# A graph network's scan loop: dot products split into one VectorE product per rank and sums on ScalarE

## The chip, the core and the metric

The kernel runs on one core of a Trainium2 chip. The time is what the device needs for one execution, in microseconds (us). Three runs of the kernel before gave 4956.03 to 4963.12 us, median 4957.18. One more execution was recorded by the hardware profiler; its rows are used below.

## The reference

Four graph layers work on 3125 nodes of 128 features and 50000 edges sorted by destination. Only the first layer matters here. It folds the messages of a node one after the other, in the order of its edges, with a non-linear addition (the Moebius addition of hyperbolic geometry):

```python
def mobius_add(x, y):
    x2 = jnp.sum(x * x, axis=-1, keepdims=True)
    y2 = jnp.sum(y * y, axis=-1, keepdims=True)
    xy = jnp.sum(x * y, axis=-1, keepdims=True)
    num = (1.0 + 2.0 * xy + y2) * x + (1.0 - x2) * y
    den = 1.0 + 2.0 * xy + x2 * y2
    return num / jnp.maximum(den, EPS)
```

For each edge, a message is made from the features of its source and of its destination, which takes one dot product of two vectors of 128, and is then added to the running total of the destination. Since the addition isn't associative, a node's messages can't be summed in another order: the layer is a scan.

## The kernel before, in words

The nodes are sorted by degree and laid out as 25 tiles of 128 nodes, one node to a partition. A tile's 128 nodes advance together. The scan goes in **steps**: a step takes five tiles (GROUP = 5) and the next four edges of each of their nodes, called **ranks** (RANKS = 4). So a step has 20 tile-ranks of 128 x 128 numbers. There are 26 steps: step 0 and the last stand alone, the 24 between them run in a hardware loop of 12 iterations with two steps each (j = 1, then j = 0 on VectorE).

Each engine has its own program, and they meet by semaphores:

- **SyncE** loads the slots of a step (which rows to gather, masks), five small DMAs, `load_slots`, each behind a value it must read from HBM first. It may do so once the messages of the step that used the same buffer are done with their slots (`scan_slots_free`). Then it stores the ranks of a step (`store_ranks`, five DMAs). The two alternate on its queue, in this order.
- **GpSimd** gathers the source rows, one indirect DMA for each of the 20 tile-ranks, into one half of `ring0`. It waits for the slots, and at each rank for `scan_free`: the totals two steps earlier are done with that part of the ring. Each rank's gathers have a semaphore of their own, `scan_gathered[j][r]`.
- **VectorE** does the arithmetic. `totals` adds the four ranks of a step to the running sums, one rank after the other, since each needs the one before. `Messages` prepares the next step's coefficients in parts; `between()` puts a part into gaps of the chain of small dependent operations of `totals`. Part 0 is the 20 dot products `c` (line 1165), each a fused multiply and sum of 128 x 128 numbers; parts 1 to 12 are 23 operations on 128 x 20 numbers; part 13 frees the slots. A part is placed at the five gaps of rank 1, then of rank 2, then of rank 3. Rank 0 has none. Part 0 therefore stands at the first gap of rank 1 and waits there for all four ranks' gathers.
- **ScalarE** multiplies, for each rank, three of five tiles of source rows with the factor `r_ba` (line 1117) once VectorE has it (`factor_ready`); VectorE does the other two (line 1277), and at line 1283 waits for ScalarE's (`rows_scaled`). At rank 0 ScalarE first copies the ranks out (line 1107), and at each step it copies five tiles of h for a later step (`copy_h`).

In the rows, L1230 is the first operation of a rank in `totals`, L1246 stands just ahead of the first gap, L1273 makes `r_ba`, L1283 is the small write behind the wait for ScalarE. Tile names: `stage` holds both the ring and the running sums u, `ta` the products, `edge_c` the dot products, `tb` the scaled rows. Everything behind the scan (three attention layers) takes the larger part of the time and is not touched.

Of the kernel before, what the change touches and what calls it, by code (L numbers as in the profile page):

```python
# [24 lines left out]
D = 128  # L25
# [46 lines left out]
def program(nc, a, out):  # L72
# [17 lines left out]
    with ExitStack() as ctx:  # L90
# [933 lines left out]
        r_ab = sb("r_ab", [P, 2, GROUP])  # L1024
        r_v1 = sb("r_v1", [P, 4, GROUP])
        r_v2 = sb("r_v2", [P, 4, GROUP])
        MESSAGE_PARTS = 14
        MESSAGES = 24
        STEP = MESSAGES + RANKS * 26
        scatter(tables[0], TW, (lambda: V.memset(u_all, 0.0), lambda: V.memset(state[:, :], 0.0),  # L1030
# [6 lines left out]
        with nc.Block() as block:  # L1037
# [54 lines left out]
            @block.scalar  # L1092
            def _(act):
                n = act.value_load(counts[0:1, 3:4], min_val=1, max_val=ITEMS // 2 - 2)

                def copy_h(step, j):
                    g = act.value_load(group_row[0:1, bass.ds(step, 1)], min_val=0, max_val=GROUPS - 1)

                    act.wait_ge(scan_slots_free, step + 1)
                    act.sem_inc(scalar_go, 1)  # L1100
                    A.copy(h_copy[:, j, :], flat(h_all[:, :, :])[:, bass.ds(g * (GROUP * D), GROUP * D)]
                           ).then_inc(h_copied, 1)

# [6 lines left out]
                def scale_rows(step, pair, j):  # L1110

                    for r in range(RANKS):
                        act.wait_ge(factor_ready, step * RANKS + (r + 1))
                        if r == 0:
                            copy_ranks(step, pair, j)
                        for k in range(SCAN_VECTOR_TILES, GROUP):
                            ins = A.activation(w_rows[:, k, :], ring0[:, j, r, k, 0:D], ACT.Identity, scale=r_ba[:, k:k + 1])  # L1117
                        ins.then_inc(rows_scaled, 1)

                copy_h(0, 0)  # L1120
                copy_h(1, 1)
                with act.Fori(0, n) as q:
                    for j in range(2):
                        copy_h(q * 2 + (j + 2), j)
                        scale_rows(q * 2 + j, q, j)
                for j in range(2):
                    scale_rows(n * 2 + j, n, j)

            @block.vector
            def _(dve):  # L1130
# [6 lines left out]
                class Messages:  # L1137
# [7 lines left out]
                    def next(self, did):  # L1145
# [6 lines left out]
                        v = lambda k: e_v[:, j, :, k]  # L1152
                        part, self.part = self.part, self.part + 1
                        if part == 0:

                            dve.wait_ge(h_copied, self.pair * 2 + (j + 1))
                            for r in range(RANKS):
                                dve.wait_ge(scan_gathered[j][r], self.pair * (16 * GROUP) + 16 * GROUP)
                        else:
                            did.need(dve, self.mark)  # L1160
                        if part == 0:
                            V.sem_inc(vector_go, 1)
                            for r in range(RANKS):
                                for k in range(GROUP):
                                    dot = V.tensor_tensor_reduce(tmp[:, r, k], src_h[:, r, k], h_copy[:, j, k * D:(k + 1) * D],  # L1165
                                                                 1.0, 0.0, ALU.mult, ALU.add, c[:, r, k:k + 1])
                            did.did(dot)
                        elif part == 1:
                            did.did(V.tensor_scalar(a, c, -2.0, 1.0, ALU.mult, ALU.add))
                            did.did(V.tensor_tensor(den, x2, y2, ALU.mult))  # L1170
                        elif part == 2:
# [10 lines left out]
                        elif part == 6:  # L1182
                            did.did(V.tensor_tensor(alpha_, a, den, ALU.mult))
                            did.did(V.tensor_tensor(beta, t, den, ALU.mult))
                            did.did(V.tensor_tensor(v(0), t, den, ALU.mult))
                        elif part == 7:
                            did.did(V.tensor_tensor(alpha_c, alpha_, c, ALU.mult))
                            did.did(V.tensor_tensor(t2, alpha_, x2, ALU.mult))
                        elif part == 8:
                            did.did(V.tensor_tensor(t, beta, y2, ALU.mult))  # L1190
                            did.did(V.tensor_tensor(t3, beta, c, ALU.mult))
                        elif part == 9:
                            did.did(V.tensor_tensor(v(1), t, alpha_c, ALU.add))
# [12 lines left out]

                def totals(j, g, base, ahead, step):
# [9 lines left out]
                    def between():  # L1217
                        if ahead is not None and ahead.part < MESSAGE_PARTS:
                            ahead.next(did)

                    dve.wait_ge(scan_did, base)
                    m_u, m_st, m_t2 = 0, 0, 0
                    for r in range(RANKS):
# [22 lines left out]
                        if r > 0:  # L1247
                            between()
# [5 lines left out]
                        if r > 0:  # L1254
                            between()
# [6 lines left out]
                        if r > 0:  # L1262
                            between()
                        did.need(dve, m)
                        m = did.did(V.reciprocal(den, den))
                        if r > 0:
                            between()
                        did.need(dve, m)
                        m = did.did(V.tensor_tensor(r_ab[:, :, :], r_nr[:, :, :], spread(den, 1, 2), ALU.mult))
                        if r > 0:  # L1270
                            between()
# [1252 lines left out]
```

## Time and profile before

| what | us |
|---|---|
| median of three runs | 4957.18 |
| the profiled execution, its own time | 4959.89 |
| its span | 4958.1 |
| scan loop, from the first dot product's start to the last operation | 487.1 to 1318.4 |

The page's second part cuts the span into 40 slices of 124 us; a digit is the busy share in tenths. The scan is in slices 4 to 11. There VectorE has 8 of 10 (shares count records, which overlap a little), GpSimd 6, ScalarE 1, TensorE nothing. VectorE's records overlap: one instruction starts before the record of the one before ends, so what an instruction costs is read from start to start and not from its duration.

### The profile page before, as it was taken

The numbers are of one execution on the slowest core, as the hardware profiler recorded it, in microseconds if no ns is written. First come the engines' busy times: TensorE is split into PE (matmuls) and PEld (weight loads), VectorE is DVE, ScalarE is ACT, GpSimd is POOL, SyncE is SP. The second block draws the span as 40 slices with busy tenths as digits, with TensorE's granted clock in tenths as the row PEclk, the third lists the DMA queues.
The fourth block names the chain that finished last, engine by engine and source line by source line (L and its number), as shares of the span: only waits on it lengthen the run. The fifth ranks groups of instructions, "written<-read, shape, count | busy, mean of one in ns | idle before, by whom it ended". The sixth has DMA issues, their size and how long they took to land. (4 is left out here: it accounts for less than half of the span.)

```text
span 4958.1 us, 72083 instructions
## 1 busy us (share of the span) xinstructions
PE 1993.8 (40%) x10841; PEld 1637.2 (33%) x10841; DVE 3388.9 (68%) x12441; ACT 1327.6 (27%) x3455; POOL 2762.2 (56%) x2864
## 2 busy tenths in 40 slices
PE   1000000000034444334444344443597686896883
PEld 1000000000024444223333233332376475575673
DVE  6651888888868888666666666666465566565664
ACT  0210111111123333201111011110265364464562
POOL 1465656666147777057776077774175374472672
PEclk9999999999965555555555655555799898897996
DMA  1011333333124444133333033332265463562661
GB/s 39 21 9 32 46 45 45 45 46 44 13 62 94 94 94 94 34 94 105 105 104 93 31 107 105 105 105 58 92 187 131 121 188 88 166 188 60 189 175 39
DMA packets 458116, 432.56 MB, mean 87 GB/s; under 512 B 285203, under 2 KB 362796, under 8 KB 457427
## 3 DMA queue, kind: packets, MB, share of 16 engines
q0 software_dynamic: 117728, 289.15, 24.5%
q1 hardware_dynamic: 340214, 141.76, 11.8%
q14 instruction: 146, 1.20, 0.1%
q8 instruction: 28, 0.46, 0.0%
HBM read 377.66 MB, written 52.93 MB: 87 GB/s over the span
## 5 line engine op out<-in xcount | busy, mean ns | idle before, releaser
L1669 POOL DMA_INDIRECT rows<-table,sources x1344 | 1296.9, 965 | 845.4 <-issue 395.1
L1717 PE MATMUL ps<-pv,ident 128*128 128x136 f32 (+1 forms) x2688 | 717.3, 447 | 1033.3 <-DVE pv L1818 1032.5
L2214 POOL DMA_INDIRECT rows<-table,sources x768 | 735.2, 957 | 697.4 <-DMA sources<-source_ranks 475.0
L1717 PEld LDWEIGHTS ps<-pv,ident 128*128 128x128 f32 x2688 | 612.6, 326 | 1133.6 <-DVE pv L1818 1133.6
L1087 POOL DMA_INDIRECT stage<-table,slot x520 | 501.5, 964 | 328.8 <-DMA slot<-slots 160.7
L903 PE MATMUL ps<-ident,htile 128*128 128x128 f32 x250 | 50.0, 348 | 1372.5 <-ACT htile L878 1362.3
L903 PEld LDWEIGHTS ps<-ident,htile 128*128 128x128 f32 x250 | 38.2, 181 | 1382.4 <-ACT htile L878 1365.0
L1682 ACT ACTIVATE pv<-dif 128x16 f32<-128x16 f32 x336 | 77.9, 232 | 1389.2 <-DVE dif L1806 1380.0
L1784 DVE TENSOR_TENSOR prod<-rows,stage 128x512 f32<-128x512 f32 x224 | 155.1, 692 | 361.0 <-issue 247.1
L2235 PE MATMUL ps<-stage,query_now 128*128 128x400 f32 x768 | 305.1, 524 | 82.7 <-ACT query_now L2328 82.6
L2411 DVE TENSOR_TENSOR prod<-rows,stage 128x512 f32<-128x512 f32 x192 | 132.9, 692 | 185.9 <-issue 148.6
L1818 DVE TENSOR_TENSOR pv<-rows,pv 128x512 f32<-128x512 f32 x336 | 230.6, 686 | 27.8 <-ACT alpha L1683 19.7
L2337 ACT ACTIVATE pv<-rows,pv 128x128 f32<-128x128 f32 x768 | 245.4, 390 | 6.2
L1117 ACT ACTIVATE tb<-stage,r_ba 128x128 f32<-128x128 f32 x312 | 102.5, 391 | 515.8 <-DVE r_ba L1273 515.8
L2269 PE MATMUL ps<-pv,ident 128*128 128x129 f32 x1536 | 217.0, 287 | 23.3 <-ACT pv L2337 21.6
L2269 PEld LDWEIGHTS ps<-pv,ident 128*128 128x128 f32 x1536 | 198.2, 202 | 27.0 <-DVE acc L2399 17.1
L2235 PEld LDWEIGHTS ps<-stage,query_now 128*128 128x128 f32 x768 | 137.4, 198 | 162.3 <-DVE peak_of L2382 70.8
L1165 DVE CUSTOM_DVE_ANT_0 ta<-stage,h_copy 128x128 f32<-128x128 f32 x520 | 112.8, 286 | 93.6 <-DMA stage<-table,slot 87.4
L2399 DVE SCALAR_TENSOR_TENSOR acc<-acc,alpha,ps 128x129 f32 x192 | 66.7, 348 | 156.0 <-issue 86.4
L2260 PE MATMUL ps<-stage,htile 128*128 128x128 f32 x1152 | 158.1, 289 | 37.1 <-ACT htile L2313 36.3
L2260 PEld LDWEIGHTS ps<-stage,htile 128*128 128x128 f32 x1152 | 141.6, 198 | 89.9 <-ACT htile L2313 70.3
L2260 PEld LDWEIGHTS ps<-stage,h_copy 128*128 128x128 f32 x1248 | 152.6, 192 | 42.7 <-ACT h_copy L2313 24.3
(484 smaller groups left out, 5603.1 us busy)
## 6 DMA issues: line engine op xcount, KB each, us to landing
x_all<-edge_bias SPq DMA_DIRECT2D x192, 400.0 KB
rows<-table,sources POOLq DMA_INDIRECT x2112, 2.8
edge_bias<-stage SPq DMA_DIRECT2D x28, 800.0 KB
table<-stage SPq DMA_DIRECT2D x150, 128.0 KB
sources<-source_ranks SPq DMA_DIRECT2D x528, 2.0 KB
stage<-table,slot POOLq DMA_INDIRECT x520
slot<-slots SPq DMA_DIRECT2D x336, 4.0 KB, 1.7
slot<-slots SPq DMA_DIRECT2D x192, 2.0 KB
```

The source lines that it names most:

```text
L1087: G.indirect_dma_start(out=ring0[:, j, r, k, :], out_offset=None, in_=tables[0], in_offset=bass.IndirectOffsetOnAxis(ap=slot0[:, j, k, r:r ...
L1165: dot = V.tensor_tensor_reduce(tmp[:, r, k], src_h[:, r, k], h_copy[:, j, k * D:(k + 1) * D], 1.0, 0.0, ALU.mult, ALU.add, c[:, r, k:k + 1])
L1669: G.indirect_dma_start(out=rows[:, j, r, 0:table.shape[1]], out_offset=None, in_=table, in_offset=bass.IndirectOffsetOnAxis(ap=sources[:, ...
L1717: mm = nc.tensor.matmul(ps[:, j % 2, 0:W], ident[:, :], pv[:, j, r, 0:W], start=(r == 0), stop=(r == RANKS - 1))
L1784: m_prod = did.did(V.tensor_tensor(prod[:, :, :], row[:, :, 0:D], spread(query, 1, RANKS), ALU.mult))
L1818: V.tensor_tensor(out4[:, :, :, 0:Ch], row[:, :, value0:value0 + D].rearrange("p r (h c) -> p r h c", h=heads), spread(out4[:, :, :, Ch], ...
L2214: G.indirect_dma_start(out=rows[:, j, r, 0:table.shape[1]], out_offset=None, in_=table, in_offset=bass.IndirectOffsetOnAxis(ap=sources[:, ...
L2235: mm = nc.tensor.matmul(ps[:, SCORE_BANK + 2 * (c % 2) + b, 0:HALF_CHUNK], query_now[:, parity, :], keys_T[:, at:at + HALF_CHUNK], start=T ...
L2260: mm = nc.tensor.matmul(ps[:, MIX_BANK, 0:D], flip[g % 4][:, b * P:(b + 1) * P], stage[:, t * W3 + D:t * W3 + 2 * D], start=(t == 0), stop ...
L2269: mm = nc.tensor.matmul(ps[:, SUM_BANK, 0:W], ident[:, :], pv[:, j, r, 0:W], start=(r == 0), stop=(r == RANKS - 1))
L2337: ins = A.activation(pv[:, j, r, 0:D], rows[:, j, r, D:2 * D], ACT.Identity, scale=pv[:, j, r, D:D + 1])
L2411: did.did(V.tensor_tensor(prod[:, :, :], rows[:, k, :, 0:D], spread(stage[:, bass.ds(t * W3 + 2 * D, D)], 1, RANKS), ALU.mult))
```

## The change

The fused dot products go. In their place VectorE multiplies, once for each rank, all five tiles of source rows with the copied h, 128 x 640 numbers, into `ta` (line 1187 of the changed kernel), and signals `products_ready`. ScalarE then reads each of the five 128 x 128 products and sums it along the row with an activation of function Identity that has an accumulated output (line 1129). The small operations, now parts 4 on, wait for all four sums.

The parts are placed by a table, PART_AT, over (rank, gap): products at (0,1), (0,2), (0,4), (1,0); the small operations at (2,0) to (2,3) one part each, (2,4) two; the same at rank 3. The slots are freed by the part at (3,0), no longer by the last. ScalarE's order is a new one: sum 0, scale 0, sums 1 and 2, scale 1, sum 3, scale 2, scale 3. `rows_scaled` now counts sums and scales together, eight to a step, with the wait values in SCALED_AT and SUMMED_AT.

```diff
-        MESSAGE_PARTS = 14
+        MESSAGE_PARTS = 16
+        products_ready = sem("products_ready")
+        SCALAR_STEP = 2 * RANKS
+        SCALED_AT, SUMMED_AT = (2, 5, 7, 8), 6
+        PART_AT = {(0, 1): 1, (0, 2): 1, (0, 4): 1, (1, 0): 1, (2, 4): 2, (3, 4): 2}
+        PART_AT.update({(r, place): 1 for r in (2, 3) for place in range(4)})
...
+                def sum_products(step, r):
+
+                    act.wait_ge(products_ready, step * RANKS + (r + 1))
+                    tmp = flat(ta[:, :, :])[:, r * GROUP * D:(r + 1) * GROUP * D]
+                    for k in range(GROUP):
+                        ins = A.activation(tmp[:, k * D:(k + 1) * D], tmp[:, k * D:(k + 1) * D], ACT.Identity,
+                                           accum_out=e_c[:, r, k:k + 1])
+                    ins.then_inc(rows_scaled, 1)
+
+                def turn(step, pair, j, last=False):
+                    if not last:
+                        sum_products(step + 1, 0)
+                    scale_rows(step, 0, pair, j)
+                    if not last:
+                        sum_products(step + 1, 1)
+                        sum_products(step + 1, 2)
+                    scale_rows(step, 1, pair, j)
+                    if not last:
+                        sum_products(step + 1, 3)
+                    scale_rows(step, 2, pair, j)
+                    scale_rows(step, 3, pair, j)
...
                         if part == 0:
-
                             dve.wait_ge(h_copied, self.pair * 2 + (j + 1))
-                            for r in range(RANKS):
-                                dve.wait_ge(scan_gathered[j][r], self.pair * (16 * GROUP) + 16 * GROUP)
+                        if part < RANKS:
+                            dve.wait_ge(scan_gathered[j][part], self.pair * (16 * GROUP) + 16 * GROUP)
+                            V.sem_inc(vector_go, 1)
+                            V.tensor_tensor(tmp[:, part], src_h[:, part], h_copy[:, j, :].rearrange("p (k d) -> p k d", k=GROUP),
+                                            ALU.mult).then_inc(products_ready, 1)
+                            return
+                        part -= RANKS - 1
+                        if part == 1:
...
+                                dve.wait_ge(rows_scaled, self.pair * (2 * SCALAR_STEP)
+                                            + ((j - 1) * SCALAR_STEP + RANKS + SUMMED_AT))
...
-                            for r in range(RANKS):
-                                for k in range(GROUP):
-                                    dot = V.tensor_tensor_reduce(tmp[:, r, k], src_h[:, r, k], h_copy[:, j, k * D:(k + 1) * D],
-                                                                 1.0, 0.0, ALU.mult, ALU.add, c[:, r, k:k + 1])
-                            did.did(dot)
...
                         elif part == 7:
                             did.did(V.tensor_tensor(alpha_c, alpha_, c, ALU.mult))
                             did.did(V.tensor_tensor(t2, alpha_, x2, ALU.mult))
+                            V.memset(step_mark[:, 0:1], 0.0).then_inc(scan_slots_free, 1)
...
-                        elif part == 13:
-
-                            V.memset(e_t3[:, 0, 0:1], 0.0).then_inc(scan_slots_free, 1)
...
-                        dve.wait_ge(rows_scaled, step * RANKS + (r + 1))
+                        dve.wait_ge(rows_scaled, step * SCALAR_STEP + (RANKS + (r + 1 if ahead is None else SCALED_AT[r])))
```

On VectorE, rank 0 of `totals` had no foreign work. These are the operations from L1276 (L1246 before), with the products of the next step among them (`ta<-stage,h_copy`); some rows are left out.

```order
+L1276 TENSOR_TENSOR r_xy<-r_hu,edge_al 128x5 [waits scan_did]
+L1279 TENSOR_SCALAR r_om<-r_om 128x5 [waits scan_did]
...
+L1282 TENSOR_TENSOR edge_v<-r_xy,r_ts 128x5
+L1187 TENSOR_TENSOR ta<-stage,h_copy 128x640 [waits h_copied,scan_gathered1_0]
+L1285 SCALAR_TENSOR_TENSOR r_den<-edge_v,r_om 128x5 [waits scan_did]
...
+L1289 TENSOR_SCALAR r_den<-r_den 128x5 [waits scan_did]
+L1187 TENSOR_TENSOR ta<-stage,h_copy 128x640 [waits scan_gathered1_1]
+L1292 RECIPROCAL r_den<-r_den 128x5 [waits scan_did]
+L1295 TENSOR_TENSOR r_ab<-r_nr,r_den 128x10 [waits scan_did]
+L1187 TENSOR_TENSOR ta<-stage,h_copy 128x640 [waits scan_gathered1_2]
+L1298 TENSOR_TENSOR r_ba<-r_ab,edge_al 128x5 [waits scan_did]
```

Three products thus stand ahead of rank 0's factor `r_ba`, each behind one rank's gathers. Rank 1 had the 20 dot products at its first gap, each as two instructions:

```order
-L1246 TENSOR_TENSOR r_xy<-r_hu,edge_al 128x5 [waits scan_did]
-L1165 ISA ta,edge_c<-stage,h_copy 128x128 [waits scan_gathered1_2,scan_gathered1_3,scan_gathered1_1,h_copied,scan_gathered1_0]
-L1165 ISA edge_c 128x1
...
-L1250 TENSOR_SCALAR r_om<-r_om 128x5 [waits scan_did]
```

Now that gap holds the fourth product alone, and the first small operation stands at rank 2's first gap, with a wait for ScalarE:

```order
+L1276 TENSOR_TENSOR r_xy<-r_hu,edge_al 128x5 [waits scan_did]
+L1187 TENSOR_TENSOR ta<-stage,h_copy 128x640 [waits scan_gathered1_3]
+L1279 TENSOR_SCALAR r_om<-r_om 128x5 [waits scan_did]
...
+L1276 TENSOR_TENSOR r_xy<-r_hu,edge_al 128x5 [waits scan_did]
+L1201 TENSOR_SCALAR edge_a<-edge_c 128x20 [waits rows_scaled]
```

So the wait for the last rank's gathers stays at the same gap, and a wait for ScalarE comes behind it, one rank later.

ScalarE's turn of one step in the changed kernel (before, it held only the lines of `rank_out` and of `tb`; registers are left out):

```order
+L1129 ACTIVATE ta,edge_c<-ta 128x128 [waits products_ready]
+L1129 ACTIVATE ta,edge_c<-ta 128x128 x4
+L1112 COPY rank_out<-stage 128x20 [waits ranks_stored1,factor_ready]
+L1121 ACTIVATE tb<-stage,r_ba 128x128 x3
...
+L1129 ACTIVATE ta,edge_c<-ta 128x128 [waits products_ready]
+L1129 ACTIVATE ta,edge_c<-ta 128x128 x4
...
+L1129 ACTIVATE ta,edge_c<-ta 128x128 [waits products_ready]
+L1129 ACTIVATE ta,edge_c<-ta 128x128 x4
+L1121 ACTIVATE tb<-stage,r_ba 128x128 [waits factor_ready]
+L1121 ACTIVATE tb<-stage,r_ba 128x128 x2
```

A sum of a product now stands ahead of each of the first two scalings, in a queue that works in order.

## Rows read from the trace of the kernel before

**Rows 1.** The page's head: the span of the profiled execution.
```profile
span 4958.1 us, 72083 instructions
```

**Rows 2.** Who waited for whom from 560 to 1200 us: total, times, longest.
```profile
ACT tb L1117 <- DVE r_ba L1273: 395.9, 60, 12.1
POOL stage L1087 <- DMA slot<-slots: 124.1, 20, 8.3
```

**Rows 3.** Timeline of VectorE, starts of ranks: start, duration, instruction, idle before.
```profile
790.36 0.17 DVE L1230 TENSOR_TENSOR r_t<-state,edge_ac 128x10 f32<-128x10 f32 x1 [5.73 <-issue]
796.28 0.16 DVE L1230 TENSOR_TENSOR r_t<-state,edge_ac 128x10 f32<-128x10 f32 x1
806.56 0.16 DVE L1230 TENSOR_TENSOR r_t<-state,edge_ac 128x10 f32<-128x10 f32 x1
812.67 0.20 DVE L1230 TENSOR_TENSOR r_t<-state,edge_ac 128x10 f32<-128x10 f32 x1
819.42 0.17 DVE L1230 TENSOR_TENSOR r_t<-state,edge_ac 128x10 f32<-128x10 f32 x1
854.04 0.17 DVE L1230 TENSOR_TENSOR r_t<-state,edge_ac 128x10 f32<-128x10 f32 x1 [5.67 <-issue]
```

**Rows 4.** The same view: the dot products of that step, and what follows.
```profile
798.60 0.29 DVE L1165 CUSTOM_DVE_ANT_0 ta<-stage,h_copy 128x128 f32<-128x128 f32 x1 [0.32 <-issue]
...
802.85 0.16 DVE L1250 TENSOR_SCALAR r_om<-r_om 128x5 f32<-128x5 f32 x1
```

**Rows 5.** The same view: a rank of the last step, without any part between.
```profile
1301.56 0.16 DVE L1230 TENSOR_TENSOR r_t<-state,edge_ac 128x10 f32<-128x10 f32 x1
1301.63 0.82 DVE L1233 TENSOR_TENSOR tb<-stage 128x640 f32<-128x640 f32 x1
1302.37 0.15 DVE L1236 TENSOR_TENSOR state<-r_t 128x5 f32 x1
...
1303.66 0.16 DVE L1253 TENSOR_TENSOR edge_v<-r_xy,r_ts 128x5 f32<-128x5 f32 x1
1303.85 0.17 DVE L1257 SCALAR_TENSOR_TENSOR r_den<-edge_v,r_om 128x5 f32<-128x5 f32 x1
...
1304.69 0.17 DVE L1273 TENSOR_TENSOR r_ba<-r_ab,edge_al 128x5 f32<-128x5 f32 x1
...
1307.04 0.16 DVE L1230 TENSOR_TENSOR r_t<-state,edge_ac 128x10 f32<-128x10 f32 x1
```

**Rows 6.** The same view, the scan's start.
```profile
487.07 0.29 DVE L1165 CUSTOM_DVE_ANT_0 ta<-stage,h_copy 128x128 f32<-128x128 f32 x1 [73.62 <-DMA stage<-table,slot]
...
513.22 0.29 DVE L1165 CUSTOM_DVE_ANT_0 ta<-stage,h_copy 128x128 f32<-128x128 f32 x1 [9.27 <-DMA stage<-table,slot]
...
535.56 0.17 DVE L1230 TENSOR_TENSOR r_t<-state,edge_ac 128x10 f32<-128x10 f32 x1 [2.24 <-issue]
```

**Rows 7.** Timeline of ScalarE: scaling in the scan; row sums just behind the scan.
```profile
804.41 0.99 ACT L1117 ACTIVATE tb<-stage,r_ba 128x128 f32<-128x128 f32 x3 [9.25 <-DVE r_ba L1273]
...
1326.56 0.29 ACT L1328 ACTIVATE tb<-stage 128x128 f32<-128x128 f32 x1
1326.76 0.19 ACT L1328 ACTIVATION_READ_ACCUMULATOR tb<-stage 128x1 f32 x1
1326.85 0.29 ACT L1328 ACTIVATE tb<-stage 128x128 f32<-128x128 f32 x1
```

**Rows 8.** SyncE's queue: its wait for freed slots in the whole scan.
```profile
SPq L1044 <- DVE edge_t L1204: 73.8, 17, 30.1
```

**Rows 9.** Timeline of SyncE's queue: start, time from first to last DMA.
```profile
818.85 11.33 SPq L1047 DMA_DIRECT2D slot<-slots  x5
...
849.19 11.15 SPq L1047 DMA_DIRECT2D slot<-slots  x5
```

**Rows 10.** Timeline of GpSimd: the first and the last gather of one step.
```profile
832.91 0.94 POOL L1087 DMA_INDIRECT stage<-table,slot  x1 [7.94 <-DMA slot<-slots]
...
857.38 0.94 POOL L1087 DMA_INDIRECT stage<-table,slot  x1 [0.30 <-issue]
```

More of the change, by code:

```diff
@@ L1108, in copy_ranks, with scale_rows @@
                            ).then_inc(ranks_copied, 1)
-                def scale_rows(step, pair, j):
-                    for r in range(RANKS):
[L1113 to L1118, printed above, removed]
+                def scale_rows(step, r, pair, j):
+                    act.wait_ge(factor_ready, step * RANKS + (r + 1))
+                    if r == 0:
+                        copy_ranks(step, pair, j)
+                    for k in range(SCAN_VECTOR_TILES, GROUP):
+                        ins = A.activation(w_rows[:, k, :], ring0[:, j, r, k, 0:D], ACT.Identity, scale=r_ba[:, k:k + 1])
+                    ins.then_inc(rows_scaled, 1)
[5 more added lines that the diff above has]
+                                           accum_out=e_c[:, r, k:k + 1])
+                    ins.then_inc(rows_scaled, 1)
+                def turn(step, pair, j, last=False):
[10 more added lines that the diff above has]
+                    scale_rows(step, 3, pair, j)
                 copy_h(0, 0)
                 copy_h(1, 1)
+                for r in range(RANKS):
+                    sum_products(0, r)
                 with act.Fori(0, n) as q:
@@ L1124, in _ @@
                         copy_h(q * 2 + (j + 2), j)
-                        scale_rows(q * 2 + j, q, j)
+                        turn(q * 2 + j, q, j)
                 for j in range(2):
-                    scale_rows(n * 2 + j, n, j)
+                    turn(n * 2 + j, n, j, last=(j == 1))
             @block.vector
@@ L1156, in next @@
                             dve.wait_ge(h_copied, self.pair * 2 + (j + 1))
-                            for r in range(RANKS):
-                                dve.wait_ge(scan_gathered[j][r], self.pair * (16 * GROUP) + 16 * GROUP)
+                        if part < RANKS:
[6 more added lines that the diff above has]
+                        if part == 1:
+                            if isinstance(self.pair, int) and self.pair * 2 + j == 0:
+                                dve.wait_ge(rows_scaled, RANKS)
+                            else:
+                                dve.wait_ge(rows_scaled, self.pair * (2 * SCALAR_STEP)
+                                            + ((j - 1) * SCALAR_STEP + RANKS + SUMMED_AT))
                         else:
                             did.need(dve, self.mark)
-                        if part == 0:
+                        if part == 1:
                             V.sem_inc(vector_go, 1)
-                            for r in range(RANKS):
-                                for k in range(GROUP):
-                                    dot = V.tensor_tensor_reduce(tmp[:, r, k], src_h[:, r, k], h_copy[:, j, k * D:(k + 1) * D],
-                                                                 1.0, 0.0, ALU.mult, ALU.add, c[:, r, k:k + 1])
-                            did.did(dot)
-                        elif part == 1:
                             did.did(V.tensor_scalar(a, c, -2.0, 1.0, ALU.mult, ALU.add))
@@ L1215, in totals, with between @@
                     ts, om, hu, xy, den, ba = (t[:, :] for t in (r_ts, r_om, r_hu, r_xy, r_den, r_ba))
-                    def between():
-                        if ahead is not None and ahead.part < MESSAGE_PARTS:
-                            ahead.next(did)
+                    def between(r, place):
+                        if ahead is not None:
+                            for _ in range(PART_AT.get((r, place), 0)):
+                                ahead.next(did)
                     dve.wait_ge(scan_did, base)
@@ L1246, in totals @@
                         m = did.did(V.tensor_tensor(xy, hu, al, ALU.mult))
-                        if r > 0:
-                            between()
+                        between(r, 0)
                         did.need(dve, m_o)
@@ L1253, in totals @@
                         m = did.did(V.tensor_tensor(v[:, 2], xy, ts, ALU.add))
-                        if r > 0:
-                            between()
+                        between(r, 1)
                         did.need(dve, m)
@@ L1261, in totals @@
                         m = did.did(V.tensor_scalar(den, den, EPS_BALL, None, ALU.max))
-                        if r > 0:
-                            between()
+                        between(r, 2)
                         did.need(dve, m)
                         m = did.did(V.reciprocal(den, den))
-                        if r > 0:
-                            between()
+                        between(r, 3)
                         did.need(dve, m)
                         m = did.did(V.tensor_tensor(r_ab[:, :, :], r_nr[:, :, :], spread(den, 1, 2), ALU.mult))
-                        if r > 0:
-                            between()
+                        between(r, 4)
                         did.need(dve, m)
```

## Prediction

> **What bounds the scan now.** I read the slices first: in the scan VectorE is busiest, but busy shares don't say whether it is waited for. So the waits came next. ScalarE waited 395.9 us for VectorE's factor and GpSimd 124.1 us for loaded slots, in a window of 640 us [rows 2]; two engines with slack. Then VectorE's own timeline, by the starts of its ranks. One step takes 5.92 + 10.28 + 6.11 + 6.75 = 29.06 us (790.36 to 819.42), and the next, which ends with the loop's jump, 34.62 us to 854.04, of which 5.67 are idle at the jump [rows 3]. That makes 63.68 us for a pair. Inside a step nothing is idle but gaps of a tenth or two. VectorE bounds the loop by its own instructions.
>
> A second chain stands close behind. SyncE's queue alternates five slot loads and five rank stores without end: from 818.85 to 849.19 one round took 30.34 us [rows 9]. Its wait for freed slots is 73.8 us in 17 waits, of which 30.1 are one wait at the start [rows 8]; the other 43.7 us, over 24 rounds, are 1.8 us a round, 3.6 a pair. Behind the slots come the gathers: 20 of them took 24.47 us from first to last start, 1.29 us each (25.7 us with the last) [rows 10]. So the loop can't go below about 63.7 - 3.6 = 60.1 us for a pair, whatever VectorE saves.
>
> **The change, part by part.**
>
> Removed: 20 dot products. By their records each would be 0.29 us and a read; but they overlap. From 798.60 to the next operation at 802.85 they took 4.25 us, 0.21 each, and 0.32 us of idle time stood ahead, in which the engine handled five waits [rows 4]. Sum 4.57 us a step.
>
> Added on VectorE: four products of 128 x 640. The trace has the same shape in the same engine with both operands in the same memory: L1233 started at 1301.63, the next instruction at 1302.37, so 0.74 us [rows 5]. Four make 2.96 us. Each has a gather wait and a small register operation of its own. The five waits of before cost 0.32 together; from nothing up to 0.32 for each of four, I take 0.1 for all, because three of the products stand where VectorE waits for its own result anyway.
>
> Moved on VectorE: 23 small operations and the freeing write. They cost the same wherever they are. What changes is what they cover. In a rank without parts, each gap shows: 1303.66 to 1303.85 is 0.19 us where an independent operation follows after 0.08, so 0.11 idle, and four such gaps make the 0.5 us by which a bare rank (1301.56 to 1307.04, 5.48 us) exceeds its instructions [rows 5]. Before, parts stood in 14 gaps; now in 14 as well (three in rank 0, one in rank 1, five each in ranks 2 and 3). No gain and no loss. Two gaps hold two parts, the second depending on the first: 2 x 0.11 = 0.2 us. The new wait for the sums at rank 2: 0.05 if they are ready.
>
> Sum for a step: -4.57 + 2.96 + 0.1 + 0.2 + 0.05 = -1.26 us. Bounds: if the waits cost nothing and the products cover better than the small operations did (0.5 us, one rank's gaps), -1.9; if each product has the full 0.32, -0.1. I take -1.3.
>
> On ScalarE: 20 activations with accumulator a step. In the trace the same shape with an accumulator starts every 0.29 us (1326.56, 1326.85), the read hidden in between [rows 7]: 1.47 us for one rank's sums, 5.9 us a step, in an engine that idles 9.25 us ahead of one scaling alone [rows 7]. But its queue works in order, so place matters, and I place it by a bare rank: the factor comes 1304.69 - 1301.56 = 3.13 us behind the rank's start [rows 5]. Rank 0 is some 0.3 us longer at its start than a bare rank (5.92 against 5.48, the rest is the copy of the ranks). Its product 0 stands behind L1253, 2.10 us in [rows 5], so it starts at about 2.4 and ends at 3.2; ScalarE sums until 4.9 with its latency; the factor comes at 3.13 + 0.3 + 3 x 0.74 = 5.6. Not late. Its scaling takes 0.99 us and the copy 0.1 [rows 7], done at 6.8. Sums 1 and 2 run to 9.8; rank 1's factor comes at 7.8 (length of rank 0: 5.92 + 2.2 - 0.35) + 0.74 + 3.1 = 11.6. Scaled at 12.7, sum 3 at 14.3. Rank 2 starts at 7.8 + 6.2 = 14.0 and reaches its first gap 1.9 us later at 15.9. The sums are ready by 1.6 us. That cover is gone if a sum takes over 0.6 us for each tile.
>
> Slots: freed at rank 3's first gap, not at its fourth. That moves SyncE's start but not its rounds. Gathers: rank 0's are now needed 2.4 us into the step, and the last rank's at 7.8 + 1.9 = 9.7 where it was 798.60 - 790.36 = 8.24 [rows 3, 4]. The gathers of ranks 0 to 2 are done 6.4 us apart, 24.47/19 x 5 each [rows 10], so the last decides, as before. The loop's jump, 5.67 us, stays.
>
> Start and end: step 0 waits at 513.22 for step 1's last gathers and ends at 535.56 [rows 6]. The gathers don't change. Behind that wait stood 4.25 us of dots, now 0.74, and 0.3 of the above: -3.2 us. The first dots at 487.07 [rows 6] also come off, hidden by that same wait. The last step has no part: 0.
>
> In all: 24 steps x -1.3 = -31.2, start -3.2, together -34.4. SyncE: a pair would be 63.7 - 2.6 = 61.1, 1.0 above its limit of 60.1. One round varies by more than that, so some waits for gathers will come; I add 1 us. Result: -33.4. The profiled execution took 4959.9 us by itself, 1.8 beyond its span [rows 1]; its time would be 4926.5. It is 2.7 above the median of the runs, 4957.2, to which the prediction refers: 4957.2 - 33.4 = 4923.8, rounded to 4924.
>
> **The rivals.**
>
> *SyncE takes the bound.* For: 3.6 us of slack for a pair, of which I spend 2.6. If a round grows by 0.5 us, as slots are loaded beside more traffic in less time, the bound is 61.1, my own forecast; with 1 us more a round it is 62.1, the gain 1.6 x 12 + 3.2 = 22 us, time 4935. Against: its rounds don't depend on anything VectorE does.
>
> *The order of ScalarE costs half.* Rank 0's scaling is behind a sum, and VectorE waits at L1308 for it. If signals between the engines add 0.3 us at each of ranks 0 and 1, 0.6 us a step are lost: 24 x 0.7 + 3 = 20 us gained, 4937. For: two new crossings a rank. Against: 0.7 and 1.8 us of cover by the sum above.
>
> *Slower: ScalarE can't hold the pace.* Two sums stand between scale 0 (done at 6.8) and scale 1's factor (11.6), ten tiles in 4.8 us; and one between product 0 (3.2) and rank 0's factor (5.6), five in 2.4. From 0.48 us a tile VectorE stalls at both, by 15 us per us of excess. At 0.57 the gain of 1.3 is used up. At 0.66 (an activation at 0.39, a read at 0.19 and a gap between) 2.7 - 1.3 = 1.4 us a step are lost, 24 x 1.4 - 3 = 31: 4988. For: the accumulator's read is an instruction of its own. Against: 0.29 from start to start in rows 7, with no wait inside a rank's five.
>
> *More than the sum.* If the products cover gaps better than I count (-1.9 a step), VectorE would pass SyncE's limit: 12 x 3.6 + 3.2 = 46, time 4911.
>
> **How the numbers follow.** A measurement of this kernel tells 0.2%, 10 us, from no change: 4947 to 4967 is "same". Chances: my forecast and what lies around it (4915 to 4931) 0.62; SyncE 0.10; ScalarE's order at half 0.10; more than the sum 0.08; no effect for a reason I don't see, with the small end of the bounds (-0.1 a step, 4952) 0.05; slower 0.05. Faster is then 0.62 + 0.10 + 0.10 + 0.08 = 0.90, less 0.02 of the half cases that fall short: 0.88; same 0.07; slower 0.05. The range takes in the best case and the half cases: 4908 to 4940.
>
> **What would show it.** A step of 27.8 us between starts of the first operation of a rank 0 (29.06 now), pairs of about 61. Ranks of about 7.8, 6.2, 6.4 and 7.4 us. The row of products: 104 of them, 0.74 us from start to start. The row of sums: 520 activations, 0.29 us apart. No idle time of VectorE ahead of the first small operation. SyncE's wait for slots down from 43.7 to some 15 us. I am wrong if ranks 0 and 1 show idle time for `tb`, if VectorE waits for gathers in most pairs, or if a step is above 28.5 us with no wait in it.

## The result, and the profile after

The changed kernel took 4930.67 us (median of 5 runs, 4927.15 to 4934.94) against 4957.18 before (median of 5). The ratio is 0.9943, 95% interval 0.9929 to 0.9958: 26.5 us faster by the medians. The forecast was 4924, range 4908 to 4940. Run again as a control beside new runs of the kernel before, the same kernel took 4922.53 (ratio 0.9931, 0.9914 to 0.9947).

The page of the profiled execution has a shorter span, and a new group on ScalarE:

```profile
span 4925.4 us, 72275 instructions
...
L1129 ACT ACTIVATE ta<-ta 128x128 f32<-128x128 f32 x520 | 152.4, 294 | 202.6 <-DVE ta L1187 202.6
```

VectorE's timeline, starts of ranks (start, duration, instruction, idle before), L1260 being what L1230 was; it answers to [rows 3]:

```profile
836.49 0.17 DVE L1260 TENSOR_TENSOR r_t<-state,edge_ac 128x10 f32<-128x10 f32 x1 [5.02 <-issue]
844.39 0.16 DVE L1260 TENSOR_TENSOR r_t<-state,edge_ac 128x10 f32<-128x10 f32 x1
850.80 0.19 DVE L1260 TENSOR_TENSOR r_t<-state,edge_ac 128x10 f32<-128x10 f32 x1
857.55 0.16 DVE L1260 TENSOR_TENSOR r_t<-state,edge_ac 128x10 f32<-128x10 f32 x1
864.23 0.17 DVE L1260 TENSOR_TENSOR r_t<-state,edge_ac 128x10 f32<-128x10 f32 x1
896.81 0.17 DVE L1260 TENSOR_TENSOR r_t<-state,edge_ac 128x10 f32<-128x10 f32 x1 [5.00 <-issue]
```

Ranks of 7.90, 6.41, 6.75 and 6.68 us: a step of 27.74 where it was 29.06, and a pair of 60.32 where it was 63.68 [rows 3]. The products and the gaps around them, the answer to [rows 4, 5], from the same view:

```profile
838.76 0.16 DVE L1282 TENSOR_TENSOR edge_v<-r_xy,r_ts 128x5 f32<-128x5 f32 x1
839.06 0.83 DVE L1187 TENSOR_TENSOR ta<-stage,h_copy 128x640 f32<-128x640 f32 x1
839.80 0.23 DVE L1285 SCALAR_TENSOR_TENSOR r_den<-edge_v,r_om 128x5 f32<-128x5 f32 x1
...
846.33 0.83 DVE L1187 TENSOR_TENSOR ta<-stage,h_copy 128x640 f32<-128x640 f32 x1
847.07 0.16 DVE L1279 TENSOR_SCALAR r_om<-r_om 128x5 f32<-128x5 f32 x1
```

A product costs 0.74 us from start to start. The first starts 0.30 us behind the start of its predecessor, where a small independent operation follows after 0.08: 0.22 us idle, at the place where it waits for h and for the gathers. The fourth starts 0.10 behind its own, L1276 at 846.23. And ScalarE beside it (start, time of the row, instruction, idle before):

```profile
840.82 0.29 ACT L1129 ACTIVATE ta<-ta 128x128 f32<-128x128 f32 x1
841.11 0.29 ACT L1129 ACTIVATE ta<-ta 128x128 f32<-128x128 f32 x1
...
842.20 0.22 ACT L1112 COPY rank_out<-stage 128x20 int32<-128x20 int32 x1 [0.71 <-DVE r_ba L1298]
...
848.63 0.99 ACT L1121 ACTIVATE tb<-stage,r_ba 128x128 f32<-128x128 f32 x3 [2.40 <-DVE r_ba L1298]
```

The sums start every 0.29 us. ScalarE is 0.71 us early for rank 0's factor and 2.40 early for rank 1's: it is never waited for. Of VectorE's waits from 560 to 1160 us (total, times, longest) this one is for another engine or a DMA:

```profile
DVE ta L1187 <- DMA stage<-table,slot: 3.0, 3, 1.8
```

and of SyncE's queue, in the same columns, these are the two in the scan, to be read beside [rows 8]:

```profile
SPq L1049 <- DVE step_mark L1221: 39.5, 11, 26.9
SPq L1057 <- ACT rank_out L1112: 26.2, 7, 11.5
```

SyncE now waits for freed slots less (39.5 us for 73.8, the 26.9 at the start included), but more often for the copied ranks, as it gets to its stores earlier. Of those 26.2 us, 21.9 are two waits behind its last slot load, where nothing waits for SyncE any more.

### The profile page after: what moved, and what is told of

Same layout as the page of the kernel before. It is cut to its first block and busy times, and to the rows that moved or that the text cites. A ratio compares the mean times of both kernels' runs of the same rounds, so it can differ in the third digit from the quotient of the medians.

```text
span 4925.4 us, 72275 instructions
## 1 busy us (share of the span) xinstructions
PE 1995.4 (41%) x10841; PEld 1639.4 (33%) x10841; DVE 3361.1 (68%) x11505; ACT 1482.4 (30%) x4495; POOL 2780.8 (56%) x2864
## 5 line engine op out<-in xcount | busy, mean ns | idle before, releaser
L1092 POOL DMA_INDIRECT stage<-table,slot x520 | 519.2, 998 | 277.4 <-issue 152.2
L1129 ACT ACTIVATE ta<-ta 128x128 f32<-128x128 f32 x520 | 152.4, 294 | 202.6 <-DVE ta L1187 202.6
L2285 PEld LDWEIGHTS ps<-stage,h_copy 128*128 128x128 f32 x1248 | 155.0, 195 | 44.7 <-ACT h_copy L2338 26.2
```

What stands on the lines that cost most here:

```text
L1092: G.indirect_dma_start(out=ring0[:, j, r, k, :], out_offset=None, in_=tables[0], in_offset=bass.IndirectOffsetOnAxis(ap=slot0[:, j, k, r:r ...
L1129: ins = A.activation(tmp[:, k * D:(k + 1) * D], tmp[:, k * D:(k + 1) * D], ACT.Identity, accum_out=e_c[:, r, k:k + 1])
L2285: mm = nc.tensor.matmul(ps[:, MIX_BANK, 0:D], flip[g % 4][:, b * P:(b + 1) * P], stage[:, t * W3 + D:t * W3 + 2 * D], start=(t == 0), stop ...
```

## How the loop is measured in what follows

A whole run's time moves by some 10 us from execution to execution, so the experiments are read mainly by one stretch of the profile: from the start of step 1 to the start of step 25 (the **24 steps**), and by the scan's end, the start of the first operation behind it. For the kernel before, first profile, step 1 starts at 535.56 [rows 6]; step 25 and the scan's end are

```profile
1295.83 0.17 DVE L1230 TENSOR_TENSOR r_t<-state,edge_ac 128x10 f32<-128x10 f32 x1 [0.94 <-DVE state L1291]
...
1318.70 3.49 DVE L1315 TENSOR_TENSOR ta<-h_all,state 128x3200 f32<-128x3200 f32 x1 [0.33 <-PEq L1037]
```

For the changed kernel the three rows are

```profile
533.72 0.17 DVE L1260 TENSOR_TENSOR r_t<-state,edge_ac 128x10 f32<-128x10 f32 x1 [2.23 <-issue]
...
1258.83 0.17 DVE L1260 TENSOR_TENSOR r_t<-state,edge_ac 128x10 f32<-128x10 f32 x1 [0.94 <-DVE state L1316]
...
1281.70 3.49 DVE L1340 TENSOR_TENSOR ta<-h_all,state 128x3200 f32<-128x3200 f32 x1 [0.33 <-PEq L1042]
```

which makes 760.27 and 725.11 us, and an end 37.0 us earlier. That is more than the 26.5 us between the medians. The first experiments ask why.

## The experiments

**The changed kernel again, and the kernel before again.** No edit.

> The changed kernel once more, unchanged, as the control for the others. Its first profile has the scan end (start of the first operation behind it) at 1281.7 us where the kernel before had 1318.7: 37.0 us earlier; but its span is only 32.7 us shorter and the medians 26.5 us apart. If what is lost behind the scan is chance (DMA jitter of the later layers), the scan end comes out within 2 us of 1281.7 again while the span moves by some us; if the change costs something behind the scan, span and scan end keep the same distance, 3643.7 us, against 3639.4 before.

Measured: median 4922.53, scan end 1278.46, span 4920.4, so 3641.9 us behind the scan (3643.7 in the first profile, 3639.4 in that of before). The second profile:

```profile
533.05 0.17 DVE L1260 TENSOR_TENSOR r_t<-state,edge_ac 128x10 f32<-128x10 f32 x1 [2.24 <-issue]
...
1255.58 0.17 DVE L1260 TENSOR_TENSOR r_t<-state,edge_ac 128x10 f32<-128x10 f32 x1 [0.94 <-DVE state L1316]
```

722.53 us for the 24 steps, with no wait for gathers at all. The end came 3.2 us from the first one, a little more than I allowed.

> The kernel before, unchanged, for a second profile. In the first its 24 steps took 760.3 us, with 62.4 us idle at the loop's jumps and 4.5 us of waits for gathers. With only the slots freed earlier they took 752.8 us, with 58.8 and none. If that 7.5 us is the early release, this profile shows 758 to 762 us and waits for gathers again; if it is chance from run to run, it comes out anywhere from 752 to 762, and the jumps' idle time moves by some us.

Measured: span 4949.7, scan end 1310.83. The second profile of the kernel before:

```profile
534.11 0.17 DVE L1230 TENSOR_TENSOR r_t<-state,edge_ac 128x10 f32<-128x10 f32 x1 [2.24 <-issue]
...
1287.96 0.17 DVE L1230 TENSOR_TENSOR r_t<-state,edge_ac 128x10 f32<-128x10 f32 x1 [0.94 <-DVE state L1291]
```

753.85 us, 6.4 less than in the first, without an edit. The idle time where the loop jumps back is 3.6 less (56.6 us in 11 jumps for 60.2; the 62.4 of the expectation has 2.24 more, which stand ahead of step 1) and the waits for gathers are 3.5 less (1.0 for 4.5). Together that is all of it. So the first profile of before, on which the prediction stands, was the slower one of the two. Taken over two profiles each, the 24 steps went from 753.9 to 760.3 down to 722.5 to 725.1: 29 to 38 us, 33 between the means. Behind the scan both profiles of before have the shortest rest, 3639.4 and 3638.9 us, and the two of the changed kernel 3643.7 and 3641.9. But the kernel before with one write moved (below) has 3642.3 and 3644.8 there, with the same code behind the scan as before. So 3 us of the scan's gain may be lost behind it or may be chance; these profiles don't decide it.

**The fused dot products at the new places.** VectorE keeps them, five for a rank; ScalarE makes one tiny copy instead of a rank's sums, so that the waits stay.

```diff
-    V.tensor_tensor(tmp[:, part], src_h[:, part], h_copy[...], ALU.mult).then_inc(products_ready, 1)
+    for k in range(GROUP):
+        dot = V.tensor_tensor_reduce(tmp[:, part, k], src_h[:, part, k], h_copy[:, j, k * D:(k + 1) * D],
+                                     1.0, 0.0, ALU.mult, ALU.add, c[:, part, k:k + 1])
+    dot.then_inc(products_ready, 1)
...
-    for k in range(GROUP):
-        ins = A.activation(tmp[...], tmp[...], ACT.Identity, accum_out=e_c[:, r, k:k + 1])
+    ins = A.copy(no_sum[:, r:r + 1], onesf[:, 0:1])
```

> The changed kernel with the old fused dot products on VectorE, five for a rank at the four new places; ScalarE does one tiny copy in place of each rank's sums, so all waits stay. Theory: the gain is the shorter work of VectorE (20 fused dots at 0.21 us against four products at 0.74). Then a step is back at 29.0 us where it is 27.7, a pair about 63, and the scan ends at 1281.7 + 24 x 1.3 = 1313 us. Rival: the gain came from the new places and the earlier release of slots; then the scan ends near 1285.

Measured: median 4958.25, ratio 0.9999 (0.999 to 1.0009). Scan end 1311.77, 24 steps 756.62 us:

```profile
531.89 0.17 DVE L1261 TENSOR_TENSOR r_t<-state,edge_ac 128x10 f32<-128x10 f32 x1 [2.23 <-issue]
...
1288.51 0.17 DVE L1261 TENSOR_TENSOR r_t<-state,edge_ac 128x10 f32<-128x10 f32 x1 [0.94 <-DVE state L1317]
```

Median ranks of 8.94, 6.66, 6.64 and 6.98 us, together 29.2. The whole gain is gone with the old operation, at the new places and with the early release. The gain comes with the exchange of the operation, not with the places; the rival falls.

**Every sum twice.** ScalarE first computes each sum into a spare place, then as before (before the first pass it waits for its own last work, without which the spare place would be written twice at once).

```diff
+    act.wait_ge(rows_scaled, ...)
+    for k in range(GROUP):
+        A.activation(flat(ta[:, :, :])[:, RG * D + k * D:RG * D + (k + 1) * D], tmp[:, k * D:(k + 1) * D],
+                     ACT.Identity, accum_out=e_c2[:, r, k:k + 1])
     for k in range(GROUP):
         ins = A.activation(tmp[...], tmp[...], ACT.Identity, accum_out=e_c[:, r, k:k + 1])
```

> Each sum on ScalarE is computed twice, the first time into a spare place, so a rank's sums take 2.9 us and not 1.47. Theory (the prediction's threshold of 0.48 us a tile): ScalarE is then late in rank 0 by about 0.8 us and in rank 1 by 0.5, a step gets 1.3 us longer, the scan ends at 1281.7 + 31 = 1313 us, and VectorE shows idle time ahead of the small write behind the scaling. Rival: ScalarE's slack is larger than the sum says, the scan ends below 1285.

Measured: one run of 4951.74, scan end 1309.03, 24 steps 753.35 us. The rows of VectorE at the wait behind the scaling, ranks 0 to 2 of one step:

```profile
792.93 0.06 DVE L1317 MEMSET r_hu<- 128x1 f32 x1 [0.75 <-ACT tb L1122]
799.93 0.06 DVE L1317 MEMSET r_hu<- 128x1 f32 x1 [0.57 <-ACT tb L1122]
806.63 0.06 DVE L1317 MEMSET r_hu<- 128x1 f32 x1
```

0.75 us lost in rank 0 and 0.57 in rank 1, where 0.8 and 0.5 were worked out; 32.5 us in 48 waits over the 24 steps. The prediction's thresholds hold from this side: at 0.58 us a tile the change gains nothing over the second profile of before (753.35 against 753.85).

**The slots freed late.** The freeing write stands behind the last part, 1.7 us later.

```diff
                         elif part == 7:
...
-                            V.memset(step_mark[:, 0:1], 0.0).then_inc(scan_slots_free, 1)
...
                         elif part == 12:
                             did.did(V.tensor_scalar(e_m1[:, j], v(3), 1.0, None, ALU.add))
+                            V.memset(step_mark[:, 0:1], 0.0).then_inc(scan_slots_free, 1)
```

> The changed kernel, but the slots are freed behind the last part of a step, 1.7 us later than at rank 3's first gap. Theory: SyncE and the gathers are now close behind VectorE, so part of the 1.7 us comes back as waits for gathers ahead of the fourth product, and the scan ends 5 to 15 us later, 1287 to 1297. Rival: SyncE's slack covers it, the scan ends at 1282 and the waits for gathers stay at 3 to 4 us in all.

Measured: one run of 4934.81, scan end 1290.14, 24 steps 734.18. VectorE's waits in this kernel, 560 to 1200 us:

```profile
DVE r_t L1260 <- issue: 57.8, 10, 6.6
DVE ta L1187 <- DMA stage<-table,slot: 8.7, 8, 1.7
```

Over the 24 steps the waits for gathers are 9.9 us (4.0 and 0 in the two profiles of the changed kernel), and the idle time at the jumps also grew, to 63.8 us in the 11 jumps (58.4 and 59.1). So it was run once more.

> The changed kernel with the late release, for a second profile and timed. Its first took 734.2 us for 24 steps against 725.1 and 722.5 of the changed kernel, of which 6 us are waits for gathers and 5 us idle at the jumps. If both come from the late release, 732 to 736 us again and a median 8 to 12 us above the changed kernel's (4931 to 4937); if the jumps are chance, about 729.

Measured: 731.83 us, scan end 1287.86; 9.5 us of waits for gathers in the 24 steps and 62.3 us at the jumps. Median 4929.14, ratio 0.9946 (0.9929 to 0.9962), where I had expected 4931 to 4937. The stretch repeats: 732 to 734 against 722.5 to 725.1, so this kernel takes 7 to 12 us more, with 5 to 10 more in waits for gathers and 3 to 5 more at the jumps (why the jumps grew is not shown). In the run's time it isn't seen: the ratio's interval overlaps those of the changed kernel, and its median lies between the two of that kernel, 4922.53 and 4930.67.

**The early release alone**, in the kernel before.

```diff
                         elif part == 10:
...
                             did.did(V.tensor_tensor(t, beta, v(1), ALU.mult))
+                            V.memset(step_mark[:, 0:1], 0.0).then_inc(scan_slots_free, 1)
...
-                            V.memset(e_t3[:, 0, 0:1], 0.0).then_inc(scan_slots_free, 1)
+                            pass
```

> The kernel before with one part of the change alone: the slots are freed at rank 3's first gap (behind the two operations of part 10) and not at its fourth. Theory: VectorE's own instructions bound that kernel, so only its waits for gathers inside the loop (4.5 us in the profile) can go; the scan ends between 1314 and 1319 us (1318.7 before). Rival: SyncE's chain took part in the bound, and the earlier start brings 10 us or more.

Measured: one run of 4954.48, 24 steps 752.79, scan end 1310.44, outside what the theory allowed. The theory compared with the slow first profile. Repeated:

> The kernel before with the early release alone, for a second profile and timed. If the release is worth 7 us, the 24 steps take 751 to 754 us again and the median is 5 to 9 us below before, ratio 0.998 to 0.999; if chance, the steps come nearer to 757 and the ratio to 1.000.

Measured: 752.78 us, median 4953.76, ratio 0.9998 (0.9989 to 1.0008). Beside 753.85 in the second profile of before, the release is worth 1 us there: the waits for gathers, 1.0 us, are gone. Nothing more. The same edit that is free in the slower kernel costs 7 to 12 us when it is taken away from the faster one.

**More work for SyncE.** One more read of a value from HBM in every slot load of the changed kernel.

```diff
                     sp.sem_inc(sync_go, 1)
+                    sp.value_load(step_items[bass.ds(step, 1), 0:1], min_val=0, max_val=ITEMS - 1)
```

> The changed kernel with one more read of a value from HBM in each of SyncE's slot loads, some 1.7 us a step. In the changed kernel's second profile SyncE waited about 35 us in 12 pairs (18 for freed slots, 17 for the ranks, start and end left out), 2.9 a pair, so its own work is 57.3 of 60.2 us. Theory: with 3.4 more it needs 60.7 and passes VectorE; waits for gathers appear and the 24 steps take 6 to 15 us longer than 722.5. Rival (the prediction's limit of 60.1 us a pair): SyncE is already at its limit, and the steps take 35 to 40 us longer.

Measured: one run of 4947.77, 24 steps 748.76 us, 26.2 more than 722.53. VectorE's waits for gathers are at 26.9 us over the 24 steps; in the window of 560 to 1200 us:

```profile
DVE ta L1188 <- DMA stage<-table,slot: 23.2, 16, 3.1
```

The 26.2 us lie between the two forecasts, and the trace says why. The first row below is all that SyncE waits in its loop here, 545 to 1235 us. The next two are the same window of the control, and the last is the control from 1200 to 1290 us, behind its last slot load:

```profile
SPq L1049 <- DVE step_mark L1222: 1.2, 2, 0.8
...
SPq L1057 <- ACT rank_out L1112: 17.4, 4, 13.2
SPq L1049 <- DVE step_mark L1221: 14.5, 7, 3.1
...
SPq L1057 <- ACT rank_out L1112: 24.3, 2, 13.2
```

With the extra read SyncE has no slack left. From its fourth slot load (531.93) to its last (1222.34) are 11 pairs; less 1.2 us of waits they are 62.7 us each. VectorE's pairs take the same 62.7 in the mean of the first 11; only the last, which has no jump, is shorter. SyncE is the bound here. The base of my expectation was wrong: the 13.2 us that I counted as slack stand behind the last slot load (1194.72), where nothing waits for SyncE. The control's loads run from 529.01 to 1194.72 with 18.7 us of waits, which is 58.8 us of work a pair and not 57.3. The extra read adds 3.9 a pair where I had 3.4.

**A version that beats both.** First only two small operations that need no sum move from rank 2 to the empty gaps of rank 1:

```diff
+        PART_AT = {..., (1, 1): 1, (1, 2): 1, ...}
...
+                        if part == RANKS:
+                            self.mark = did.did(V.tensor_tensor(den, x2, y2, ALU.mult))
+                            return
+                        if part == RANKS + 1:
+                            self.mark = did.did(V.tensor_scalar(t, x2, -1.0, None, ALU.add))
+                            return
```

> The changed kernel; the two small operations that need no sum (x2*y2 and x2-1) move from rank 2 to the empty second and third gaps of rank 1. Theory: they cost the same there but cover 0.1 us of waiting each, so rank 1 grows by less than 0.1 and rank 2 shrinks by 0.2: 24 x 0.2 = 5 us, the 24 steps take 717 to 720 us where they took 722.5 and 725.1. Rival: rank 2 has other waits of its own, no change.

Measured: one run of 4917.61, 24 steps 719.28 us, scan end 1274.35. Median rank 2 of 6.31 us for 6.74, rank 1 6.36 for 6.30: 0.37 a step, twice what was expected. That would be 8.9 us; 5.1 us of waits for gathers took part of it back, against none in the control.

Then the last operation is freed of the one ahead of it:

```diff
-                        else:
+                        elif part != 12:
                             did.need(dve, self.mark)
...
-    did.did(V.tensor_scalar(e_m1[:, j], v(3), 1.0, None, ALU.add))
+    did.did(V.scalar_tensor_tensor(out=e_m1[:, j], in0=t2, scalar=1.0, in1=t, op0=ALU.add, op1=ALU.add))
```

> As the one before, and the last small operation is computed from the same two inputs as the one ahead of it, (t2 + 1) + t, so that it no longer waits for it. Theory: another 0.1 us in rank 3's last gap, together 0.3 us a step: the 24 steps take 715 to 718 us, the scan ends near 1272 to 1275, and the time is 5 to 8 us below the changed kernel's 4922 to 4931, about 0.8% below the kernel before. Rival: the places behind fill up with gather waits, as SyncE is close, and the scan ends at 1278 as before.

Measured: median 4915.48 (4907.85 to 4917.95, 5 runs), ratio 0.9913 (0.9899 to 0.9927). All five runs are below all nine of the changed kernel, but the two kernels weren't run side by side, and this interval overlaps that of the changed kernel's second set (0.9914 to 0.9947). Scan end 1273.27:

```profile
531.97 0.17 DVE L1264 TENSOR_TENSOR r_t<-state,edge_ac 128x10 f32<-128x10 f32 x1 [2.21 <-issue]
...
1250.39 0.17 DVE L1264 TENSOR_TENSOR r_t<-state,edge_ac 128x10 f32<-128x10 f32 x1 [0.94 <-DVE state L1320]
```

718.42 us. Rank 3's median fell from 6.72 to 6.57, which is 3.6 us over 24 steps, of which 0.9 arrived: waits for gathers are at 7.2 us. Against the control VectorE saved 11.6 us by its own work (the table below), the 24 steps are 4.1 shorter, and 7.2 went into waits for gathers. By these single profiles, more than half of what VectorE saves beyond the changed kernel is lost there.

## Why the prediction was right, point by point

This table takes the 24 steps apart. "Own" is VectorE's time for a step when the idle time at the 11 jumps, the waits for gathers and the 0.9 us ahead of step 25 are taken off. SyncE's work is the time for a pair between its fourth and its last slot load, less its waits there.

| profile | 24 steps, us | jumps | gathers | own, a step | SyncE's work, a pair |
|---|---|---|---|---|---|
| before, first | 760.27 | 60.2 | 4.5 | 28.94 | 59.9 |
| before, second | 753.85 | 56.6 | 1.0 | 28.97 | 58.7 |
| changed, first | 725.11 | 58.4 | 4.0 | 27.57 | 59.7 |
| changed, second | 722.53 | 59.1 | 0 | 27.60 | 58.8 |
| more work for SyncE | 748.76 | 59.6 | 26.9 | 27.55 | 62.7 |
| tighter | 718.42 | 59.4 | 7.2 | 27.12 | 59.2 |

- **VectorE bounds the loop.** Right; what VectorE's instructions lost, the loop lost, and putting the old ones back brought it all back.
- **Removed 4.57, added 2.96 us a step.** Right: 0.74 us for each product. The fused dots cost 0.21 each at the new places as well. Their records say 0.29 and a read; the sum by durations would have been 20 x (0.286 + 0.081) = 7.3 us and that term of the forecast 3.1 x 24 = 74 us too good.
- **Waits and gaps.** The sum was right, not its parts. VectorE's own step went from 28.94 and 28.97 to 27.57 and 27.60, so -1.37 where I took -1.3 (bounds -0.1 to -1.9). But the first product has 0.30 us ahead of it, which I had at nearly nothing, and rank 2 came to 6.74 where I wrote 6.4, rank 3 to 6.68 where I wrote 7.4. That these misses cancel in part is luck. Own time repeats to 0.03 us a step; waits for gathers and jumps are what moves from profile to profile.
- **ScalarE's place in the sum.** Right, and the sharpest part: 0.7 us of slack at rank 0 were worked out and 0.71 measured; rank 1 1.8 worked out, 2.40 measured. No wait of VectorE for a sum in the loop. The rule of the Trainium skill ("VectorE: DVE Perf Modes", section "The TRN2 errata — SBUF-src ops pay a fixed extra latency per instruction") fits the activation, 293 ns, but the accumulator's read is hidden; here too the next one starts after 0.29 us. (By that rule rank 0's sums would have ended at 3.2 + 2.4 + the 0.2 of latency = 5.8 and not at the 5.7 that I wrote; it changes nothing here.)
- **SyncE's limit of 60.1 us a pair.** Right for the profile that it was read from, and somewhat high for the others. In SyncE's loop of the kernel before, 545 to 1235 us, the view has one row; the two waits for copied ranks, which also stand in the view of the whole scan, come behind its last slot load (1240 to 1310 us):

```profile
SPq L1044 <- DVE edge_t L1204: 40.4, 15, 5.8
...
1232.51 11.16 SPq L1047 DMA_DIRECT2D slot<-slots  x5
...
SPq L1052 <- ACT rank_out L1107: 23.6, 2, 13.8
```

  From 532.87 to 1232.51, less 40.4, its work is 59.9 us a pair. In the twelve profiles without the extra read it lies between 58.3 and 59.9, and for both kernels the profile with the longer rounds of SyncE is the one with more waits for gathers. They came at 4.0 and 0 us where I had 1, and are the next bound. At 62.7 us of work SyncE takes over, as the experiment shows.
- **The start, -3.2 us.** Mis-sized: step 1 starts at 533.72 and 533.05, against 535.56 and 534.11, so -1.8 between the first profiles and -1.1 between the second. The last gather of step 1 is awaited at 514.00 for 513.22 in the first profiles, and step 0 was 19.7 behind it instead of 19.1.
- **The sum.** -33.4 forecast; the medians give -26.5 in the first set and -34.8 in the second; the scan's end moved by -29 to -40 between single profiles, -34.7 between the means of two. The forecast was made against a profile of before whose loop was 6.4 us longer than the next one's. So the mechanism and the size are right within what these runs resolve; that the errors of the start (too much) and of the step (too little) nearly cancel is luck.

## What to carry to other kernels

Read what an instruction costs from start to start. Here a fused operation with an accumulator costs 0.21 and not 0.37 us, and an exchange that by durations looks like 7.3 - 3.3 = 4.0 us a step is worth 1.4. When work moves to an idle engine, write down that engine's queue in order, with the time each item can start and the time each result is needed; the smallest difference is the slack, and doubling the moved work on the chip tests it in one run. When you count the slack of a second chain, stop at the last item that somebody still waits for: a long wait behind it is no slack, and counting it made the chain look 1.5 us a pair shorter than it is. And take two profiles of the kernel before: the same loop varied by 6 us here, half of it in waits for that chain and half at the jumps, as much as a small edit brings.

## What the runs showed of the hardware

Each time VectorE's loop jumps back, VectorE is idle for 5.0 us at least, in every kernel, and in some iterations up to 6.6: 56 to 64 us in 11 jumps, more than the change brought. Not all of that is the jump. The row of step 1 [rows 6] has 2.24 us of idle time with no jump ahead of it: there VectorE's sequencer, the part that handles registers and branches, reads three group numbers (`group_of` in the code), one after the other, and at each jump it does so again. The rest is the branch: from it to the sequencer's next instruction the traces show 2.8 us at least and up to 4.4. The three reads, 2.2 us in each of 11 iterations, are an estimated 25 us, about as much as the whole change brought; no run here takes them out.

ScalarE's loop, whether its body holds forty sums or none, has 0.16 to 0.24 us of idle time at the same place, with 0.24 to 0.30 from its branch to the next instruction, while three scalings that it was given before still run. What makes one engine's branch take ten times as long as the other's, and what makes VectorE's vary, no run here tells apart. The two profiles with the slots freed late have the most at the jumps (63.8 and 62.3 us), but two profiles of the kernel before differ by 3.6 as well. It stays open.
